# TensorE multiplies constants while it waits for the first keys of either batch to be normalised

**Trace summary.** How to read it: one execution, slowest core, us unless ns; L and a number is a source line. 1 busy time by engine, 2 the same in 40 slices (tenths; PEclk the granted TensorE clock), 3 DMA queues, 4 the chain that set the end, 5 groups by cost and what they waited for, 6 DMA issues and landing times.

```text
span 372.3 us, 5935 instructions
## 1 busy us (share of the span) xinstructions
PE 312.2 (84%) x1987; PEld 159.5 (43%) x1987; DVE 253.3 (68%) x676; ACT 183.3 (49%) x368; POOL 163.3 (44%) x188
## 2 busy tenths in 40 slices
PE   0987997967899999999669999799999898057993
PEld 0433442434344444646544453333335264026881
DVE  5896779497477777438978997546666764405773
ACT  2353864761966666350169621245552712008991
POOL 4632754591855675569800100222233310620665
PEclk9996998755899999999998999699999996569996
DMA  7910000140000000000300000011212100154010
GB/s 235 300 47 0 0 3 0 15 169 2 1 2 2 0 3 0 2 2 3 114 0 2 1 0 3 1 57 57 62 58 70 46 0 2 71 150 107 24 34 5
DMA packets 13742, 15.35 MB, mean 41 GB/s; under 512 B 2944, under 2 KB 10123, under 8 KB 13584
## 3 DMA queue, kind: packets, MB, share of 16 engines
q1 hardware_dynamic: 12848, 13.38, 12.3%
q0 software_dynamic: 864, 1.58, 1.3%
HBM read 13.28 MB, written 4.01 MB: 46 GB/s over the span
## 4 chain that ended last, share of the span: by engine, by line
PE 48%; DVE 21%; issue 10%; POOL 9%; ACT 9%; DMA 2%; POOLq 0%; ACTq 0%; DVEq 0%
PE ps L635 7%; POOL el L551 6%; PE ps L1676 6%; PE ps L1556 4%; DVE e L987 2%; PE ps L622 2%; PE ps L1570 2%; PE ps L1724 2%; PE ps L1738 2%; PE ps L673 2%; PE ps L678 2%; PE ps L453 2%; PE ps L668 2%; PE ps L647 2%; PE ps L351 2%
## 5 line engine op out<-in xcount | busy, mean ns | idle before, releaser
L551 POOL TENSOR_TENSOR el<-e,eh 128x512 f16<-128x512 f32 x40 | 45.5, 1157 | 33.6 <-ACT eh L541 33.6
L764 DVE TENSOR_REDUCE qT<-ps 128x2 f32<-128x308 f32 x64 | 27.4, 470 | 21.6 <-PE ps L635 21.6
L538 ACT ACTIVATE e<-ps 128x512 f32<-128x512 f32 x40 | 24.6, 616 | 29.4 <-PE ps L401 14.9
L1379 POOL TENSOR_TENSOR big<-stage,big 128x512 f16<-128x512 f32 x16 | 18.6, 1182 | 44.1 <-ACT big L1517 44.1
L563 DVE TENSOR_REDUCE mx<-ps 128x2 f16<-128x308 f32 x64 | 27.8, 480 | 8.8 <-PE ps L382 8.3
L635 PE MATMUL ps<-kT,big 64*128 64x308 f32 x128 | 29.1, 486 | 2.3 <-DVE qT L764 2.2
L1395 POOL DMA_INDIRECT out<-work,ids_i x15 | 16.7, 1117 | 24.9 <-DVE work L1265 17.7
L1556 PE MATMUL ps<-stage,ctxT 128*128 128x512 f32 x48 | 24.9, 666 | 1.0 <-DVE work L1079 0.8
L1676 PE MATMUL ps<-big,work 128*128 128x512 f16 x96 | 22.8, 395 | 2.7 <-DVE work L1126 2.7
L541 ACT ACTIVATE eh<-ps 128x512 f16<-128x512 f32 x40 | 24.8, 620 | 0.0
L351 PE MATMUL ps<-ident 128*128 128x512 f16 x36 | 12.9, 487 | 13.7 <-issue 13.6
(11 more groups left out here) (267 smaller groups left out, 717.9 us busy)
## 6 DMA issues: line engine op xcount, KB each, us to landing
stage<-w_in SPq DMA_DIRECT2D x16, 256.0 KB, 2.9
sorted_tokens<-unused_in SPq DMA_DIRECT2D x1, 1927.5 KB, 13.4
stage<-wdown_in SPq DMA_DIRECT2D x1, 1024.0 KB, 4.7
work<-sorted_tokens SPq DMA_DIRECT2D x3, 258.0 KB, 5.3
work<-sorted_tokens SPq DMA_DIRECT2D x3, 256.0 KB, 3.4
stage<-wk_in SPq DMA_DIRECT2D x1, 512.0 KB, 3.5
pay<-x_in SPq DMA_DIRECT2D x1, 512.0 KB, 7.9
stage<-wv_in SPq DMA_DIRECT2D x1, 512.0 KB, 8.7
```

The source lines that it names most:

```text
L538: act.activation(e32[:, slot, :], ps[:, s_bank(i), :], ACT.Exp).then_inc(s_e, 1)
L551: pool.tensor_tensor(el[:, g % 2, slot, :], e32[:, slot, :], eh[:, g % 2, slot, :], ALU.subtract).then_inc(s_el, 1)
L764: dve.tensor_reduce(mx1[:, g % 2, t, 2 * u:2 * u + 2], ps[:, max_bank(TB * g + t, u), 0:2 * M].rearrange("p (j m) -> p j m", j=2), AX.X, A ...
```

**Timings so far.**

- median of 3 runs: 371.25 us (369.6 to 373.86)
- profiled execution, own time: 374.12 us
- its span: 372.3 us
- mean granted TensorE clock: 0.904
- TensorE matmul busy: 312.2 us (84%) x1987
- DVE / ACT / POOL busy: 253.3 / 183.3 / 163.3 us
- share of the chain that ended last: PE 48%, DVE 21%, issue 10%, POOL 9%, ACT 9%

**Reference program.**

```python
q = (hidden_states @ Wq).reshape(B, N, NH, HD)      # B, N, NH, HD = 2, 512, 16, 64
k = (encoder_hidden_states @ Wk).reshape(B, M, NH, HD)   # M = 154
v = (encoder_hidden_states @ Wv).reshape(B, M, NH, HD)
q = layernorm(q, q_gamma, q_beta)
k = layernorm(k, k_gamma, k_beta)
scores = einsum('bhnd,bhmd->bhnm', q, k) * HD ** -0.5
out = einsum('bhnm,bhmd->bhnd', softmax(scores), v)
x = x + tanh(g_xattn[0]) * (out @ Wo + bo)
x = x + tanh(g_ffn[0]) * moe_0(layernorm(x))
x = x + tanh(g_xattn[1]) * linear_feature_attention_1(context, layernorm(x))
x = x + tanh(g_ffn[1]) * moe_1(layernorm(x))
```

**Patch.**

`keys_transposed` runs constant matmuls ahead of its wait for the doubled keys: four of them for g = 0, after a wait for the constant and for the four normalised halves of batch 0's tiles; and thirteen for g = 4 (NG), eight at once and five after a wait for the first half of tile 3. They write bank 7, which the transposes that follow overwrite.

```diff
@@ -1563,6 +1563,14 @@
                     pe.wait_ge(s_xf, 2)
                 else:
                     pe.wait_ge(s_kf, g)
+                if g == 0:
+                    pe.wait_ge(s_cst, 1)
+                    pe.wait_ge(s_km, 4)
+                    busy(pe, 7, 4)
+                if g == NG:
+                    busy(pe, 7, 8)
+                    pe.wait_ge(s_km, 7)
+                    busy(pe, 7, 5)
                 pe.wait_ge(s_km2, 2 * b + 2)
```

**Estimate beforehand.** TensorE's output in the two projection stretches, which ScalarE and the vector engine wait for, was taken to lie on the path. Each gives back 0.8 + 1.8 = 2.6 us, 2.3 surviving: 371.25 - 4.6 = 366.6 us, range 363.5 to 370.

**Outcome.** Change in run time: -0.88%.

| | before | with the change |
|---|---|---|
| median of 20 runs each | 373.46 us (369.6 to 376.38) | 369.64 us (367.65 to 373.09) |
| ratio of the times | | 0.9912, 95% interval 0.9887 to 0.9937 |
| profiled execution, own time | 374.12 us | 368.12 us |
| its span | 372.3 us | 366.3 us |
| mean granted TensorE clock in it | 0.904 | 0.931 |

The kernel is faster by 0.9% (3.3 us by the ratio). The two profiled executions lie 6.0 us apart, more than the medians do (3.8 us).

A forecast was written before the change was run, and what follows sets the result against it.

The forecast's parts named there:

- The cause: Projections: TensorE idles 2.23 us before batch 0, 2.78 before batch 1, wakes at half clock; constant matmuls there keep it full.
- I take 2.3 us of each as surviving: 4.6 us in all: Two projection stretches: 2.3 us of each one's 2.6 survives, as ScalarE has its own key copies to do between.
- 0.8 + 1.8 = 2.6 us: Behind each projection wait: TensorE time given back at full clock, about 0.8 on eight transposes and 1.8 on four matmuls.
- The share that survives: Of about 2.6 us given back on TensorE in each projection stretch, 2.3 us shortens the kernel.
- The base: Time of the whole kernel before the change, 371.25 us, from which the gain of 4.6 us was subtracted.
- Faster by over 1%: Outcome class for the whole kernel's time, given a chance of 0.60.
- within 1%: Outcome class for the whole kernel's time, given a chance of 0.36.
- The first gain is thus the less certain one: Batch 0 wait: matmuls begin only when tile 1's keys are normalised; about 1 us stays idle, so its gain is less certain.
- The cost of the constants: Wait before batch 1: thirteen constant matmuls take at most 3.8 us against 2.78 us of wait, less if pipelined.
- The way to end slower: Before batch 1: clock drops anyway, thirteen half-speed matmuls delay transposes about 2.5 us: 373.8 us; slower by over 1%: 0.04.
- The third fall: After 75 us, behind the projection stretches: TensorE's clock falls there too, and this stays with the change.

**Why the prediction was right in its cause and too large in its size.**

**The cause holds.** The prediction said that TensorE wakes from its two longest waits in the projections at half clock, and that filling them keeps the clock up. With the change the eight transposes behind the two waits fell from 2.55 and 2.63 us to 1.80, and the four matmuls behind the transposes from 3.78 to 1.98 us, at a granted clock of 1.00. The main cause of the 0.9% is this clock. In three traces with both waits filled, the stage from the first key normalisation to the first query transposes took 47.9, 48.6 and 48.5 us, and in five of the kernel before 51.8 to 54.5 us. The rest of the span behind it was 293.7 to 295.8 us in these eight. With only the four constant matmuls before batch 0 the stage took 51.0 us, with only the thirteen before batch 1 49.6 us. With one constant matmul in place of four and of thirteen it took 52.0 us, and the second stretch was back at 2.66 and 3.78 us. One detail was off: at the first wait TensorE did not wake at half clock, but fell to it 0.1 to 1.2 us later in all five traces of the kernel before.

**The step that failed is the size: "I take 2.3 us of each as surviving: 4.6 us in all".** Measured were 3.3 us for the whole (ratio 0.9912; 3.0 us in a second set of runs), 1.7 us with only the four matmuls before batch 0 and 1.2 us with only the thirteen before batch 1, the last not clear of the noise. The term that was mis-sized is the 0.8 + 1.8 = 2.6 us that the half clock costs in each stretch. It was read from one execution, and the low clock does not last equally long each time. In five traces of the kernel before it lasted 3.4, 6.8 or 10.2 us behind the wait at batch 0 and 3.4 or 6.8 us behind that at batch 1, although the waits themselves were the same (2.23 and 2.77 to 2.78 us). In the shortest traced execution (371.85 us) it lasted 3.4 us behind both. There the transposes and the four matmuls took 0.2 + 1.3 us more than at full clock (1.75 and 1.98 us) at batch 0 and 0.1 + 1.6 us more at batch 1, about 1.6 us each in place of 2.6. The stage took 51.8 us; against the 48.6 of a trace of the changed kernel that leaves 3.2 us to win, about what the medians show. In the four longer ones 4.0 to 5.9 us were to be won in this stage (52.6 less 48.6, 54.5 less 48.6). The execution that the sum was read from took 374.12 us and was longer than most: 12 of the first 20 runs of the kernel before and 23 of the 31 later ones took less.

The share that survives, 2.3 of 2.6 us or 88%, was about right: counted in the same way, TensorE's extra time was 3.3 us in the shortest of the five traces and 7.3 us in the longest, and the stage was 3.2 and 5.9 us longer than 48.6. The worst fit is another trace, with 5.8 us of extra time and a stage 4.0 us longer.

The Trainium skill, "TensorE: Matmul & The Clock Gate", section "What's actually happening", says that the window in which the chip watches TensorE's activity is free-running and does not reset when a kernel starts, so that the point at which the clock changes at a kernel's start varies from run to run. The five traces show such a variation in the middle of a kernel too: behind the same wait of 2.23 us the fall came between 0.1 and 1.2 us after TensorE had gone on.

**The base was off as well.** The predicted 366.6 us started at 371.25 us, the median of three runs; twenty gave 373.46. So the time measured, 369.64 us, lies 3.0 us above the forecast, inside the range but at its edge, of which 2.2 us are the base and 0.8 us the gain (3.8 us by these medians). Both errors lie the same way, and the range was wide enough to hold both. Faster by over 1% was called likeliest at 0.60; the measured 0.9% falls just short, in the class "within 1%" that had 0.36, though the interval (0.9887 to 0.9937) reaches past 1%.

**"The first gain is thus the less certain one" did not come true.** The prediction feared that 1 us of idle time ahead of the four matmuls could let the clock fall. TensorE did sit idle there for 1.12 us in one trace of the changed kernel (in the other for only 0.14 us), and the clock stayed at 1.00. Filling that time with four more matmuls changed nothing (369.71 us against 369.33), and the four matmuls before batch 0 alone gave no less than the thirteen before batch 1 alone (1.7 and 1.2 us, a difference within the noise).

**The cost of the constants was bounded rightly.** At most 3.8 us for thirteen was allowed; they took 2.97 us, and the transposes began 0.06 us after the copy that they wait for. The way to end slower, thirteen matmuls at half clock in front of the transposes, did not occur.

**The third fall stayed, but not always in the same place.** The prediction left the low clock after 75 us as it was. The attention's first scores do run at half clock in both kernels, and the stretch from the first query transposes to the last subtraction on GpSimd kept its 88.3 and 88.4 us. But the last key transposes, which took 2.45 us behind a wait of 1.26 us before, took 1.80 us behind 1.36 us in one trace of the changed kernel and 2.51 us behind the same wait in the other. This 0.7 us, ahead of which nothing was changed, is the difference between the stages of 47.9 and 48.6 us.

**What stays open.** Only one trace shows an execution of the kernel before below 374 us, and none shows one of the shortest (369.6 us). That these have still less low clock in the two stretches is argued from that one, not shown. Low time is not the whole of it either: two traces of the kernel before with 6.8 us of it behind both waits had stages of 53.7 and 52.6 us. Nor is it settled how the gain splits between the two fills: the two intervals (0.9916 to 0.9981, and 0.9951 to 1.0021) overlap.

**What to carry to other kernels.**

In this kernel TensorE's waits of 2.2 and 2.8 us in the middle of dense work were paid twice, as the wait and as the slow matmuls behind it. Where such a wait can't be removed, it is worth trying constant matmuls in it: thirteen of them, 2.97 us in all, delayed nothing here, as the transposes behind them began 0.06 us after the copy that they waited for. Size such a gain from several executions: here one trace of either kernel promised 5.8 us where the medians had 3.0 to 3.8. Before summing up rows of a trace, compare its own time with the median of many runs: the 2.8 us between two traces of the kernel before (371.85 and 374.66 us) lay in just the stage whose rows the sum had counted.

**What the runs showed of the hardware that was not expected.**

- The same wait of 2.23 us was followed by 3.4, 6.8 or 10.2 us at 1.2 GHz in five executions of one kernel.
- The fall did not come with the waking of TensorE. Behind the wait of 2.23 us it came 0.1 to 1.2 us later, and the eight transposes took anything from 1.99 to 2.55 us. Behind a wait of 1.23 us, with only the thirteen matmuls before batch 1, it came 1.8 us later: the transposes took 1.77 us and only the matmuls behind them were slow (3.68 us). At the wait of 2.77 to 2.78 us it came 0.5 to 0.6 us before TensorE woke in three traces and 0.4 and 1.6 us after in two.
- Waits shorter than the two filled ones could be followed by the low clock too. Ahead of the last key transposes TensorE waited 1.15 to 1.36 us, and in every trace of every kernel the clock fell within 2.4 us behind that wait. Waits of 0.74 to 1.19 us ahead of a projection, at about 44 us, were followed by four matmuls at full clock (1.98 us) in all eight traces that had one.
- Four constant matmuls of 1.02 us in all, after 1.12 us of idle time, held the clock up; one of 0.38 us, after 1.12 and before 0.65 us of idle time, did not (3.18 us for the four matmuls behind).
